# A fused attention, Mamba and ternary feed-forward layer: a first phase in quarters with its loads reordered, and another order on GpSimd and in the accumulator banks in Mamba

### Which function is being tuned?

```python
# x (64, 32, 256), ctx (64, 257, 256), all float32
x = x + cross_attention(layernorm(x), ctx)      # 16 heads of 16, softmax over 257 keys
x = x + mamba(layernorm(x))                     # per sequence of 32 tokens
x = x + ffn(layernorm(x))                       # ternary weights, 8-bit tokens

# queries:      q = layernorm(x) @ Wq + bq
# mamba:        x = rmsnorm(h) * norm_w;  z, xBC, dt = split(x @ in_w)     # 256 -> 5152
#               xBC = silu(conv4(xBC) + conv_b);  dt = softplus(dt + dt_bias)
#               h_t = exp(dt*A) * h_{t-1} + dt * x_t B_t;  y = h_t C_t + D * x
#               g = y * silu(z);  g = g / rms(g, 8 groups) * gate_w;  out = h + g @ out_w
# ffn weights:  Wq = clip(round(W / s), -1, 1) * s,  s = max(mean|W|, 1e-5)   # 1024x256, 256x1024
```

### What was edited?

In the first phase the tokens are loaded and normalised in quarters, two tiles go through each transpose, projection and copy, and the output bias and the low query parts are added in smaller pieces. The weights are made ternary in two VectorE operations each; the transposes are in float32, and the copy behind them takes the rounding constant away. The first four context loads are issued in the first phase, its end no longer waits for the store of the weights, and eight small parameters of Mamba are loaded during attention. In Mamba the low part of the gate's weights is made by VectorE, GpSimd makes its scan weights and the next tokens' low part ahead of a gating, and the decays of the first tile use the two banks of the transposes (`pX`).

```diff
@@ query_phase: loads
-                for i in range(NL):
+                load_x(0)
                 sp.dma_start(wq[:], ...)
                 sp.dma_start(bq[:], ...)
-                sp.dma_start(bo[:], ...)
+                for i in range(1, NL):
+                    load_x(i)
                 sp.dma_start(w1[:], ...)
+                sp.dma_start(wk[:], ...).then_inc(in_kv, 16)
+                sp.dma_start(wv[:], ...).then_inc(in_kv, 16)
                 sp.dma_start(w2[:], ...)
...
+                for k in range(NBUF):
+                    at.load(sp, a, k, k)
...
-                    (nine small parameters of Mamba)
-                sp.wait_ge(wT_ok, 4)
+                sp.wait_ge(wT_ok, 8)
                 sp.dma_start(sh.w1T_dram, at.w1T[:]).then_inc(at.out_wT, 16)
                 sp.dma_start(sh.w2T_dram, at.w2T[:]).then_inc(at.out_wT, 16)
-                sp.wait_ge(out_wT, 32)
+                sp.wait_ge(in_v, 80)
@@ query_phase: gpsimd
+                for m in range(4):
+                    q_low(m)
                 pool.wait_ge(in_bo, 16)
+                for m in range(4, NP):
+                    for t in range(4 * (m - 4), 4 * (m - 3)):
+                        x_bias(t)
+                    q_low(m)
@@ query_phase: vector
+                def normalise(i):
+                    part = slice(i * TL, (i + 1) * TL)
+                    dve.wait_ge(in_x[i], 16)
+                    for t in range(i * TL, (i + 1) * TL):
+                        dve.bn_stats(stats[:, t, :], sh.x[:, t, :]).then_inc(stats_ok, 1)
+                    ... (aggregate, root and reciprocal of the quarter)
+                    for t in range(i * TL, (i + 1) * TL):
+                        dve.tensor_scalar(xn[:, t, :], sh.x[:, t, :], mv[:, t, 0:1], rstd[:, t:t + 1],
+                                          ALU.subtract, ALU.mult).then_inc(xn_ok, 1)
+                for i in range(NL):
+                    normalise(i)
...
                 for i in range(2):
                     chain(dve.tensor_scalar(wrow[i], wrow[i], wrecip[:, i:i + 1], 1.0, ALU.mult, ALU.min))
                     chain.settled()
-                    chain(dve.tensor_scalar(wrow[i], wrow[i], -1.0, ROUND, ALU.max, ALU.add))
-                    chain.settled()
-                    dve.tensor_scalar(tern[:, i, :], wrow[i], -ROUND, None, ALU.add).then_inc(tern_ok, 1)
+                    dve.tensor_scalar(wrow[i], wrow[i], -1.0, ROUND, ALU.max, ALU.add).then_inc(tern_ok, 1)
@@ query_phase: tensor (tokens_t and scalar's copies in the same way, two tiles m)
+                def query(m):
+                    pe.wait_ge(xnT_ok, m + 1)
+                    if m >= 2:
+                        pe.wait_ge(q_ok, 2 * DC * (m - 1))
                     for c in range(DC):
                         for e in range(DC):
+                            ins = pe.matmul(pQ[:, m % 2, c * 2 * P:(c + 1) * 2 * P], wq[:, e, c * P:(c + 1) * P],
+                                            xnT[:, m % 2, e, :], start=(e == 0), stop=(e == DC - 1))
...
-                    (the sums' matmul ahead of the last four tiles)
+                (the sums' matmul behind all queries and the tail rows)
...
+                for i in range(8):
+                    j, half = i // 2, i % 2
+                    pe.wait_ge(tern_ok, j // 2 + 1)
...
+                        ins = pe.transpose(pW[i % 2][:, (n % 4) * P:(n % 4 + 1) * P], src, sh.ident[:, :])
@@ attention_phase: loads
+                    at.load(sp, a, k, k % NBUF)
+                    if 8 <= k < 40 and k % 4 == 0:
+                        parameters(k // 4 - 2)
@@ mamba_phase: gpsimd
                 tokens_low(0)
-                for c in range(DC):
-                    pool.wait_ge(wzh_ok, c + 1)
-                    low_part(pool, wz[:, 1, c, :], wz_in[:, c, :], wz[:, 0, c, :]).then_inc(wzl_ok, 1)
...
                     for g in range(MG):
-                        gate(u, g)
                         if g + 2 < MG:
                             group_weights(u, g + 2)
-                        if g == 5 and more:
+                        gate(u, g)
+                        if g == 4 and more:
                             tokens_low(u + 1)
@@ mamba_phase: scalar
-                    act.activation(dec[:, q, :], pM[:, :], ACT.Exp).then_inc(dec_e, 1)
+                    act.activation(dec[:, q, :], (pM if q else pX)[:, :], ACT.Exp).then_inc(dec_e, 1)
@@ mamba_phase: vector
+                def gate_weights_low(c):
+                    dve.wait_ge(wzh_ok, c + 1)
+                    low_part(dve, wz[:, 1, c, :], wz_in[:, c, :], wz[:, 0, c, :]).then_inc(wzl_ok, 1)
                 norms(0)
+                gate_weights_low(0)
                 dt_raw(0)
+                gate_weights_low(1)
                 dt_series(0)
@@ mamba_phase: tensor (the two banks of pT are now the halves of one pair, pX)
                 def decays(u, q):
                     pe.wait_ge(r_ok, 2 * (2 * u + q + 1))
-                    if q == 0:
-                        pe.wait_ge(acc_ok, FREE + 2 * MG * u)
-                    else:
-                        pe.wait_ge(dec_e, 2 * u + 1)
+                    pe.wait_ge(acc_ok, ACC + 2 * MG * u - (0 if q else MG // 2))
...
                 def x_t(u, g):
                     pe.wait_ge(silu_ok, NCP * u + AHEAD + g + 1)
+                    if g == 0:
+                        pe.wait_ge(dec_e, 2 * u + 1)
```

More of the change, by code:

```diff
@@ L150 @@
 N_MASKS = 19
+NBUF = 4
 W_PARTS = 8
-N_PARAMS = 9
+N_PARAMS = 8
 class Chain:
@@ L182, in query_phase @@
     TL = NT // NL
+    NP = NT // 2
     with ExitStack() as ctx:
@@ L194, in query_phase @@
         rstd = sb("q_rstd", [P, NT])
-        xn = sb("q_xn", [P, TL, D])
-        xnT = sb("q_xnT", [P, 2, DC, P])
+        xn = sb("q_xn", [P, NT, D])
+        xnT = sb("q_xnT", [P, 2, DC, 2 * P])
         wq = sb("wq", [P, DC, D])
@@ L215, in query_phase @@
         wrecip = sb("wrecip", [P, 2])
-        pW = [ctx.enter_context(nc.psum_tensor(f"q_pW{i}", [P, 1024], BF16)) for i in range(2)]
+        pW = [ctx.enter_context(nc.psum_tensor(f"q_pW{i}", [P, 512], F32)) for i in range(2)]
         pS = ctx.enter_context(nc.psum_tensor("q_pS", [P, 512], F32))
@@ L220, in query_phase @@
         pV = ctx.enter_context(nc.psum_tensor("q_pV", [P, 512], F32))
-        made, made_dve, in_w, in_bo, in_tail, in_v = (
-            sem(n) for n in ("made", "made_dve", "in_w", "in_bo", "in_tail", "in_v"))
+        made, made_dve, in_w, in_bo, in_tail, in_kv, in_v = (
+            sem(n) for n in ("made", "made_dve", "in_w", "in_bo", "in_tail", "in_kv", "in_v"))
         in_x = [sem(f"in_x{i}") for i in range(NL)]
@@ L229, in query_phase @@
             sem(n) for n in ("tailT_ps", "tailT_ok", "vtail_ps", "vtail_ok", "bqs_ok"))
[L231 to L234, removed]
+        high_ok, low_ok, qlow_ok = (sem(n) for n in ("high_ok", "low_ok", "qlow_ok"))
+        in_ffn, ones_ok, wsum_ok, wsum_ps, setup, tern_ok, wT_ps, wT_ok = (
+            sem(n) for n in ("in_ffn", "ones_ok", "wsum_ok", "wsum_ps", "setup", "tern_ok", "wT_ps", "wT_ok"))
         x_rows = a["x"].rearrange("(t b) l d -> (b l) t d", b=BT)
@@ L256, in _ @@
[L256 to L268, removed]
@@ L269, in _ @@
-                sp.wait_ge(wT_ok, 4)
-                sp.dma_start(sh.w1T_dram, w1T[:]).then_inc(out_wT, 16)
-                sp.dma_start(sh.w2T_dram, w2T[:]).then_inc(out_wT, 16)
-                sp.wait_ge(out_wT, 32)
+                sp.dma_start(bo[:], a["bo"].partition_broadcast(P)).then_inc(in_bo, 16)
+                sp.dma_start(at.bvT[:], a["bv"].rearrange("(c p) -> p c", p=P), allow_slow_non_contiguous=True).then_inc(in_v, 16)
+                sp.dma_start(at.bk[:], a["bk"].rearrange("(c p) -> p c", p=P), allow_slow_non_contiguous=True).then_inc(in_v, 16)
@@ new lines, in _ @@
+                for k in range(NBUF):
+                    at.load(sp, a, k, k)
+                sp.dma_start(at.bv[:], a["bv"].partition_broadcast(P)).then_inc(in_v, 16)
+                sp.dma_start(at.wo[:], a["wo"].rearrange("(c p) n -> p c n", p=P)).then_inc(in_v, 16)
+                sp.dma_start(sh.a_log[:], a["A_log"].partition_broadcast(P)).then_inc(in_v, 16)
+                sp.wait_ge(wT_ok, 8)
+                sp.dma_start(sh.w1T_dram, at.w1T[:]).then_inc(at.out_wT, 16)
+                sp.dma_start(sh.w2T_dram, at.w2T[:]).then_inc(at.out_wT, 16)
@@ L277, in _, with q_low, x_bias @@
                 pool.memset(ones[:, :], 1.0).then_inc(ones_ok, 1)
-                pool.wait_ge(in_bo, 16)
[L279 to L287, removed]
+                def q_low(m):
+                    pool.wait_ge(q_ok, 2 * DC * (m + 1))
+                    tok = slice(m * 2 * P, (m + 1) * 2 * P)
+                    low_part(pool, at.qT[:, 1, :, tok], at.qT[:, 1, :, tok], at.qT[:, 0, :, tok]).then_inc(qlow_ok, 1)
+                def x_bias(t):
+                    pool.wait_ge(xn_ok, t + 1)
```

(198 more changed lines are left out.)

27 lines of the change are left out of this document (9 added, 18 removed).

### Where does the old version spend its time?

How to read it: one execution, slowest core, us unless ns; L and a number is a source line. 1 busy time by engine, 2 the same in 40 slices (tenths; PEclk the granted TensorE clock), 3 DMA queues, 4 the chain that set the end, 5 groups by cost and what they waited for, 6 DMA issues and landing times. The chain is left out here.

```text
span 1255.2 us, 29878 instructions
## 1 busy us (share of the span) xinstructions
PE 1076.7 (86%) x10396; PEld 927.6 (74%) x10396; DVE 926.6 (74%) x2285; ACT 677.5 (54%) x1586; POOL 633.7 (50%) x682
## 2 busy tenths in 40 slices
PE   4499999999999999559988889988889888885566
PEld 4488888888888888458787777867778787774354
DVE  6657776767777777588686878868788686785896
ACT  4455555565556656346365553745637355461475
POOL 3466666666667887546345362553645436361200
PEclk9689999999999999679999999989999898999598
DMA  7211111111111220100000000000000000001001
GB/s 180 66 56 52 59 50 58 59 42 40 35 42 48 75 64 1 68 0 2 1 0 0 0 0 0 0 0 0 0 0 0 0 0 0 1 1 55 5 30 34
DMA packets 32825, 35.24 MB, mean 28 GB/s; under 512 B 13777, under 2 KB 22417, under 8 KB 32529
## 3 DMA queue, kind: packets, MB, share of 16 engines
q1 hardware_dynamic: 32784, 34.73, 9.1%
HBM read 31.57 MB, written 3.15 MB: 28 GB/s over the span
## 5 line engine op out<-in xcount | busy, mean ns | idle before, releaser
L1327 DVE SCALAR_TENSOR_TENSOR xc<-m_pC,conv_w,xc 128x248 f32<-128x248 f32 (+2 forms) x576 | 224.2, 458 | 18.3 <-ACT xc L1136 18.2
L654 ACT ACTIVATE prob<-a_pS,nmax 128x257 f32<-128x257 f32 x256 | 119.5, 473 | 176.5 <-DVE nmax L701 157.3
L1452 PE MATMUL m_pC<-m_xrTs,w_high 128*128 128x256 f32 x768 | 156.1, 308 | 43.3 <-POOL m_xrTs L65 29.5
L1136 ACT ACTIVATE xc<-m_pC,conv_b,conv_w 128x256 f32<-128x256 f32 x192 | 98.0, 563 | 144.7 <-PE m_pC L1452 144.6
L1452 PEld LDWEIGHTS m_pC<-m_xrTs,w_high 128*128 128x128 f32 x768 | 120.9, 203 | 55.7 <-POOL m_xrTs L65 30.9
L1090 POOL TENSOR_TENSOR sz<-xc,sz 128x512 f32<-128x512 f32 x64 | 99.0, 1547 | 104.9 <-DVE xc L1348 104.9
L1098 POOL TENSOR_TENSOR m_r<-las,upto 128x1024 fp32r<-128x1024 f32 x32 | 60.6, 1914 | 136.0 <-PE m_pM L1477 85.1
L65 POOL TENSOR_TENSOR kT<-kT_in,kT 128x257 fp32r<-128x257 f32 x128 | 88.8, 694 | 70.5 <-ACT kT L642 70.2
L1044 POOL TENSOR_TENSOR wt<-gm,dec 128x512 f32<-128x512 f32 x64 | 86.5, 1356 | 69.1 <-DVE gm L1335 69.1
L65 POOL TENSOR_TENSOR ctxT<-ctxT_in,ctxT 128x512 fp32r<-128x512 f32 x64 | 75.9, 1187 | 87.7 <-DVE ctxT L60 87.7
L701 DVE TENSOR_REDUCE nmax<-a_pS 128x2 f32<-128x514 f32 x128 | 88.7, 693 | 38.7 <-PE a_pS L862 37.7
(11 more groups left out here) (217 smaller groups left out, 2457.7 us busy)
## 6 DMA issues: line engine op xcount, KB each, us to landing
ctx_rows<-in_ctx SPq DMA_DIRECT2D x64, 256.0 KB, 2.6
w_stage<-in_in_w SPq DMA_DIRECT2D x8, 388.0 KB, 3.2
x_all<-in_x SPq DMA_DIRECT2D x4, 512.0 KB, 5.8
w<-in_w SPq DMA_DIRECT2D x2, 1024.0 KB, 10.4
w_out<-in_out_w SPq DMA_DIRECT2D x4, 512.0 KB, 4.2
sz<-in_in_w SPq DMA_DIRECT2D x2, 1024.0 KB, 6.2
out<-f_y SPq DMA_DIRECT2D x16, 128.0 KB, 1.7
w1T_dram<-w1T SPq DMA_DIRECT2D x1, 512.0 KB, 2.6
```

Source lines behind the costliest of these rows:

```text
L654: act.activation(prob[:, i, g, 0:S], pS[:, half, 0:S], ACT.Exp, bias=nmax[:, i, c, half:half + 1], accum_out=rsum[:, i, g:g + 1]).then_inc ...
L1136: act.activation(conv_out(j), pC[s % 2][:, i * W2:(i + 1) * W2], ACT.Identity, bias=conv_b[:, j:j + 1], scale=conv_w[:, j, TAPS - 1:TAPS]) ...
L1327: ins = stt(out, new, conv_w[:, j, TAPS - 1 - k:TAPS - k], out, ALU.mult, ALU.add)
L1452: ins = pe.matmul(pC[s % 2][:, i * W2:(i + 1) * W2], w[:, c, col:col + P].bitcast(F32R), xrTs[:, xp, c, :].bitcast(F32R), start=(n == 0 an ...
```

### How fast was the old version?

| what | value |
|---|---|
| median of the runs | 1256.31 us |
| the profiled execution's own time | 1256.96 us |
| its span in the trace | 1255.2 us |
| mean granted TensorE clock | 0.941 of full speed |
| TensorE matmuls busy | 1076.7 us (86%) |
| VectorE busy | 926.6 us (74%) |
| ScalarE busy | 677.5 us (54%) |
| GpSimd busy | 633.7 us (50%) |

### Faster or slower?

The edit saved 5.5% of the run time.

The changed kernel took 1186.94 us, the median of four runs (1182.29 to 1189.72), against 1256.51 us for the kernel before, the median of four as well (1253.26 to 1256.99): 69.6 us less, a ratio of 0.9448 with a 95% interval of 0.9411 to 0.9485. The forecast of 1220.5 us had the direction right and half of the size; the time lies 19 us under its range.

The account below looks back on a forecast made before the run. The prediction took a serial chain to bound the first phase and TensorE to be the busiest engine in the passes. It summed 1256.3 - 15.5 - 5.4 - 15 = 1220.4 us and predicted 1220.5 us, range 1206 to 1236 us.

Parts of the forecast that it names:

- The first phase: Serial chain before attention: attention's first transposes near 46 us instead of 61.72 us, 15.5 us saved, all on the path.
- Mamba's start: With GpSimd's two 128x2048 subtractions moved to VectorE, the decay series and everything behind it start some 5.4 us earlier.
- The passes: Mamba's seven passes: TensorE's waits for token parts and accumulations shrink, part comes back; 2.1 us each, 15 us saved.
- The decays' banks: In Mamba's passes, other banks should remove much of TensorE's wait for accumulations ahead of the decays, 9.5 us in six passes.
- The way to the other side: Mamba: blocked GpSimd delays weights and gates over 5 us per pass, VectorE's subtractions the start; 1262 us; chance slower 0.03.

### Why was the prediction wrong?

**The cause of the outcome.** The kernel became 69.6 us faster, and the main cause is the place of one GpSimd operation in Mamba, the low part of the next pass's tokens. Before the change TensorE waited 4.2 us for it in each pass and then ran 3 to 6 us at half its clock. With this operation alone moved ahead in the kernel before, the kernel took 1216.46 us instead of 1255.31; with it alone moved back in the changed kernel, 1217.25 us instead of 1186.94. It is worth 30 to 39 us of the 70, and about 13 us of that are matmuls that no longer run at the lower clock.

**The first phase: right, at the high end.** I expected the weights' chain to end near 41 us, its copies near 45 us and attention's first transposes near 46 us, 15.5 us earlier than before. They stand at 41.3, 45.4 and 46.98 us, 14.7 us earlier. In two further traces with the same first phase attention starts at 50.0 and 49.8 us, so the saving is 11 to 15 us. Two things were read from rows: large VectorE operations cost 3.25 us beside GpSimd against 1.23 us without it (they now take 1.63 to 2.18 us), and the store and the first loads at the phase's end were a plain wait. The parts of this saving were not taken apart by a run.

**Mamba's start: right.** I expected 5.4 us from taking two 4.5 us subtractions off GpSimd, beside which two tiny VectorE operations had lasted 3.69 and 4.12 us. The stretch became 5.9 us shorter, and the two now take 0.23 and 0.19 us. The Trainium skill, page "SBUF — State Buffer", section "Who interferes with whom", says that VectorE and GpSimd share one pair of ports as an exclusive lock, so that of two instructions that need it the later one blocks until the earlier one is done. The trace agrees: the two lasted until 532.56 and 537.00 us, and the subtractions of about 4.5 us that had begun before them until 532.5 and 536.95 us. No run moved the subtractions alone.

**The passes: the term that failed.** I counted 2.1 us for each of seven passes, 15 us in all; the trace shows 49.4 us, 7.1 for each. Two steps of that term were wrong.

- I took the removable waits from the waits table, 4.2 us for the token parts and 1.6 us for the accumulations in each pass, 5.8 in all, and then cut them to 2.1 because part would "come back as waits for the scan or for VectorE". Next to nothing came back: the two waits fell from 40.6 us to 6.4, and small waits that grew by 3.6 us are outweighed by others that shrank. TensorE's idle time in the seven passes fell by 35.5 us, 5.1 for each, and VectorE's own waits for the scan fell too (63.0 us to 29.4). TensorE was busy 88% of these passes (471.81 of 535.90 us) and VectorE 78%: with TensorE as the limit and the others waiting for it, a removed TensorE wait is gained nearly whole. With the token parts moved alone, 29.5 us of wait went and the idle time fell by 27.3 us. The cut to 2.1 had no row behind it.
- I left out the clock. TensorE's busy time in the passes fell by 13.9 us with the same 3883 matmuls, because after each 4.2 us idle stretch the granted clock stood at 0.50 and two matmuls took 0.63 us instead of 0.40. That this is the clock's doing and not the wait's is shown by the run in which TensorE filled the wait with 30 useless matmuls per pass: the operands came no earlier, the mean clock in the passes went from 0.96 to 1.00, and the kernel was 10.4 us faster. The row for it stood on the page before: the slices of the passes showed 9s and 8s in the clock, where attention, busy throughout, had only 9s after its first slice. The term fell short by 34 us: about 21 us by the cut and 14 us by the clock.

The Trainium skill, page "TensorE: Matmul & The Clock Gate", section "Why this matters for your kernels", warns that idle gaps between bursts of matmuls put TensorE back to half rate; the trace agrees, with a granted clock of 0.54 behind the 4.2 us gap and 1.00 a few microseconds later.

**The decays' banks: a real wait, but the smaller part.** With the decays of both tiles back in one bank pair the changed kernel took 1200.62 us instead of 1186.94: 13.7 us, of which 11.1 us is the wait for the accumulations that the trace before shows. Its passes also hold 4.8 us more of busy time. There the clock fell in three passes instead of one, behind a 0.93 us wait for the tokens and not behind the wait that the banks bring.

**The way to the other side** was that a GpSimd blocked on the next tokens would delay its last weights and gates by more than 5 us in each pass. It did not happen: the waits of GpSimd show none for the tokens, and TensorE's wait for their low parts fell to 0.9 us per pass. (The 1262 us given for it is not the sum either: 1220.4 and 40 make 1260.4.)

**What stays open.** Undoing the tokens costs 29.9 us of the passes and undoing the banks 15.4, 45.3 of 49.4 together. The rest is the order of scan weights and gating, or the way the parts act together; the new order was not run alone. Moving the tokens ahead took 40.5 us off the passes of the kernel before; moving them back in the changed kernel added only 29.9. There the scan weights still stood ahead of the gating, and the wait that came back was 3.4 us long instead of 4.2. The parts of the first phase and of Mamba's start were not run apart. All figures of stretches come from one trace of each kernel.

### What carries over to other kernels?

When the engine that limits a stretch waits for another one, count its wait whole, unless a row shows what takes its place. When that engine is TensorE, look at its matmuls right behind the wait: if the same shape takes longer there than ahead of it, the wait costs more than its length (here 4.2 us of waiting and about 2 us of slower matmuls in each pass, 13.9 us over seven). If the wait can't be removed, matmuls whose result nobody reads can be put into it, as long as they end before the operands come (here the convolution's first matmuls followed them, and 0.78 us of wait was left).

### What did the runs show of the hardware?

- Thirty matmuls more per pass made the kernel 10.4 us faster (ratio 0.9916, 0.9894 to 0.9938), because they kept the granted clock at 1.00 through a 4.2 us wait.
- Behind seven waits of 4.2 us, and in another run behind seven of 3.4 us, the granted clock fell to 0.50 every time. At waits of 0.93 us it fell in one pass of seven in the changed kernel and in three of seven with the decays' banks put back, and at waits of 1.6 us elsewhere in the latter run in none. The length of the wait alone does not say whether the clock falls.
- Two VectorE operations of 128x64 that take 0.23 and 0.19 us lasted 3.69 and 4.12 us, each until the GpSimd subtraction that had begun before it was done.
